# Attention layer: division, lower halves of output and input on VectorE, small group-norm steps on GpSimd, projections at ends of heads

## The chip, the cores and the metric

The kernel runs on one core of one Trainium2 chip. The time is device microseconds of that core for one execution of the whole program, and the number to beat is the median of several executions. Profiles come from one extra execution; its span runs from the first instruction to the last.

## The reference

The input is 16 images of 256 channels by 32 x 32 pixels, fp32. Two layers follow each other. The change touches the first alone, which is this:

```python
xn = group_norm(x, n_weight, n_bias)                  # 8 groups of 32 channels
qkv = jnp.einsum('oc,bcn->bon', qkv_w, xn_flat) + qkv_b[None, :, None]
qkv = qkv.reshape(B, 3, NH, dh, N)                    # NH = 4 heads, dh = 64, N = 1024
a = jax.nn.softmax(jnp.einsum('bhci,bhcj->bhij', q, k) * sc, axis=-1)
o = jnp.einsum('bhij,bhcj->bhci', a, v).reshape(B, Cc, N)
proj = jnp.einsum('oc,bcn->bon', p_w, o) + p_b[None, :, None]
return x + proj.reshape(B, Cc, H, W)
```

The second layer adds a 3 x 3 depthwise convolution, linear attention in windows and a two-layer MLP without a nonlinearity. It works on the output of the first and starts when the first has ended.

## The kernel before

Each engine has its own instruction list, written out by hand, and semaphores order them. TensorE's operands are of type fp32r, and a product that has to be exact is made of three: both operands are split into an upper and a lower part (`_u` and `_l`), and upper x upper, upper x lower and lower x upper are summed.

The first layer goes image by image. The first and the last image stand by themselves; the 14 between are one loop. An image has four heads `h` of eight steps `j`, and a step `(h, j)` handles 128 of the 1024 keys. In a step:

- TensorE makes `scores` (keys x queries, four matmuls of 512 columns), and two steps later `weigh`: the product of the values with the probabilities, six matmuls (four with the upper parts of the probabilities, `p_u`, then two with the lower parts, `p_l`), summed over the head in the tensor `av`, of which there is one.
- ScalarE takes the exponential (`p_f`) and rounds it (`p_u`).
- GpSimd makes `p_l = p_f - p_u` (L812).
- For the next head, TensorE makes the scores a second time the other way round (`row_scores`, L352; the list `MAX_AT` puts eight of them in steps 2, 2, 2, 3, 3, 4, 4, 5), VectorE takes their row maxima (L646), and at step 6 a transpose and `place_max` put these in the operands of the next head's scores.

Other work is strewn in at steps given by constants at the file's head: the products of q, k and v (`QK_AT`, `V_AT`), the group norm of the next image (`STATS_AT`, `GROUP_AT`, `RSTD_AT`, `AFFINE_AT`, `NORM_AT`), and the projection of a finished pair of heads (`PROJ_AT`, L304 with `pw`), which VectorE adds to the residual `yt` (L676, L679).

TensorE's results other than `av` rotate through three PSUM buffers (`slot`). `products0` lists every product of an image in order, and product k takes slot k mod 3; it waits until the reader of product k - 3 has freed it. So a reader that is late holds TensorE three products on, and an inserted product changes who waits for whom. Two more waits matter: the first `weigh` of a head (at step 2 of it) needs `av` copied out by VectorE (`copy_out`, L664) and its sums read by ScalarE (`log_sum`, L539), and ScalarE's `log_sum` of an even head waits until the division of the pair before is done (`o_n_ready`), since it overwrites `rec`.

When a pair of heads is done, `av` is divided by the row sums (`o_n = o_n * rec`, L820, GpSimd), rounded (`o_u`, L668, VectorE) and its lower part made (`o_l = o_n - o_u`, L824, GpSimd); the projection needs both. The normalised input goes the same way: `xn_u` and `xn_f` on ScalarE (L556, L563), `xn_l = xn_f - xn_u` on GpSimd (L830). The group norm's tensors of 128 x 2 elements (L705 to L735) are VectorE's.

Steps are named (head, step) below, and a row maximum "of step 2" is one of the three that `MAX_AT` puts there. The transition from head 0 to head 1 and that from head 2 to head 3 close a pair.

## Time and profile before

| | |
|---|---|
| median of 3 runs | 3011.1 us (3008.22 to 3012.47) |
| the profiled execution | 3013.95 us, span 3012.2 us |
| first layer | to about 2079 us of the span |
| second layer | from about 2083 us |
| busy, whole span | TensorE 88%, VectorE 64%, ScalarE 64%, GpSimd 62% |
| images 1 to 14 | 124.5 to 126.1 us each |

Busy time of TensorE is not a measure of its rate: matmuls overlap, so 0.4 us long ones start about 0.23 us apart. What is lost is seen in the waits and in the distances between starts.

### The profile page before, as it was taken

The numbers are of one execution on the slowest core, as the hardware profiler recorded it, in microseconds if no ns is written. First come the engines' busy times: TensorE is split into PE (matmuls) and PEld (weight loads), VectorE is DVE, ScalarE is ACT, GpSimd is POOL, SyncE is SP. The second block draws the span as 40 slices with busy tenths as digits, with TensorE's granted clock in tenths as the row PEclk, the third lists the DMA queues.
The fourth block names the chain that finished last, engine by engine and source line by source line (L and its number), as shares of the span: only waits on it lengthen the run. The fifth ranks groups of instructions, "written<-read, shape, count | busy, mean of one in ns | idle before, by whom it ended". The sixth has DMA issues, their size and how long they took to land. (4 is left out here: it accounts for less than half of the span.)

```text
span 3012.2 us, 36894 instructions
## 1 busy us (share of the span) xinstructions
PE 2654.4 (88%) x12136; PEld 2111.9 (70%) x12136; DVE 1916.4 (64%) x2013; ACT 1937.8 (64%) x2104; POOL 1856.7 (62%) x810
## 2 busy tenths in 40 slices
PE   4999999999999999999999999995698988989897
PEld 3777777777777777777777777774476777777676
DVE  3655646556465564655646556453788898888983
ACT  3666666666666666666666666663467677676764
POOL 2677677776777767777677776775235344453444
PEclk8999999999999999999999999997798989989899
DMA  3124222242222422224222242222010111101100
GB/s 98 43 65 111 70 63 70 64 110 70 63 70 65 109 70 63 70 60 114 70 63 70 61 112 70 49 70 83 15 43 29 42 42 42 42 28 42 42 29 29
DMA packets 56128, 189.35 MB, mean 63 GB/s; under 512 B 8083, under 2 KB 10390, under 8 KB 56086
## 3 DMA queue, kind: packets, MB, share of 16 engines
q1 hardware_dynamic: 56086, 188.80, 23.2%
q8 instruction: 25, 0.41, 0.1%
q14 instruction: 17, 0.14, 0.0%
HBM read 54.55 MB, written 33.55 MB: 29 GB/s over the span
## 5 line engine op out<-in xcount | busy, mean ns | idle before, releaser
L812 POOL TENSOR_TENSOR p_l<-p_f,p_u 128x1024 fp32r<-128x1024 f32 x512 | 1222.2, 2399 | 571.0 <-ACT p_u L531 568.8
L526 ACT ACTIVATE p_f<-slot 128x1024 f32<-128x1024 f32 x512 | 524.6, 1025 | 474.7 <-PE slot L379 471.4
L646 DVE TENSOR_REDUCE neg_max<-slot 128x1 f32<-128x1024 f32 x512 | 598.1, 1214 | 133.6 <-PE slot L352 132.9
L531 ACT CAST p_u<-p_f 128x1024 fp32r<-128x1024 f32 x512 | 537.6, 1050 | 16.2
L352 PE MATMUL slot<-key,qry 128*128 128x512 f32 x1024 | 315.7, 411 | 84.2 <-DVE yt L679 27.0
L398 PE MATMUL av<-p_l,v_on 128*128 128x512 f32 x1024 | 332.2, 406 | 43.4 <-POOL p_l L812 42.5
L377 PE MATMUL slot<-qry,key 128*128 128x512 f32 x1024 | 328.3, 402 | 14.8 <-DVEq L717 11.0
L393 PE MATMUL av<-p_u,v_on 128*128 128x512 f32 x1024 | 332.7, 406 | 5.2 <-DVE o_n L664 5.2
L1567 POOL TENSOR_SCALAR q_w<-q_w 128x1024 f32<-128x1024 f32 x32 | 88.4, 2765 | 403.0 <-ACT q_w L1247 403.0
L395 PE MATMUL av<-p_u,v_lo 128*128 128x512 f32 x1024 | 327.5, 401 | 0.0
L379 PE MATMUL slot<-qry,key 128*128 128x512 f32 x1024 | 321.9, 395 | 0.0
L352 PEld LDWEIGHTS slot<-key,qry 128*128 128x128 f32 x1024 | 183.4, 190 | 176.3 <-ACT p_f L526 39.0
L1373 DVE SCALAR_TENSOR_TENSOR conv<-y_pad,tap,conv 128x1024 f32<-128x1024 f32 x224 | 288.1, 1286 | 16.0 <-ACT conv L1212 11.2
L398 PEld LDWEIGHTS av<-p_l,v_on 128*128 128x128 f32 x1024 | 190.8, 191 | 110.1 <-POOL p_l L812 67.6
L377 PEld LDWEIGHTS slot<-qry,key 128*128 128x128 f32 x1024 | 191.8, 191 | 62.5 <-DVEq L717 11.6
L395 PEld LDWEIGHTS av<-p_u,v_lo 128*128 128x128 f32 x1024 | 195.7, 191 | 46.3
L379 PEld LDWEIGHTS slot<-qry,key 128*128 128x128 f32 x1024 | 194.7, 190 | 46.7
L393 PEld LDWEIGHTS av<-p_u,v_on 128*128 128x128 f32 x1024 | 183.6, 190 | 54.5 <-issue 10.1
L1144 PE MATMUL slot<-v,k_w 128*128 128x130 f32 x512 | 92.3, 347 | 117.5 <-ACT k_w L1281 117.5
L504 ACT ACTIVATE qk_u<-slot,vecs 128x1024 fp32r<-128x1024 f32 x64 | 71.4, 1116 | 170.2 <-PE slot L304 170.2
L664 DVE COPY o_n<-av 64x1024 f32<-64x1024 f32 x64 | 77.9, 1217 | 158.4 <-PE av L398 158.0
L1144 PEld LDWEIGHTS slot<-v,k_w 128*128 128x128 f32 x512 | 86.8, 257 | 120.9 <-ACT k_w L1281 119.6
(172 smaller groups left out, 5018.6 us busy)
## 6 DMA issues: line engine op xcount, KB each, us to landing
qry<-qk_u SPq DMA_DIRECT2D x128, 256.0 KB, 4.8
key<-qk_u SPq DMA_DIRECT2D x128, 256.0 KB, 4.7
xt<-in_x SPq DMA_DIRECT2D x16, 1024.0 KB, 7.0
yt<-in_x SPq DMA_DIRECT2D x16, 1024.0 KB, 4.9
key<-qk_l SPq DMA_DIRECT2D x64, 256.0 KB, 5.0
qry<-qk_l SPq DMA_DIRECT2D x64, 256.0 KB, 4.5
layer_out<-yt SPq DMA_DIRECT2D x16, 1024.0 KB, 4.8
y_in<-layer_out SPq DMA_DIRECT2D x16, 1024.0 KB, 4.9
```

The source lines that it names most:

```text
L352: mm = nc.tensor.matmul(out[:, n], qry1[:, h % HEADS0, i * P:(i + 1) * P], key1[:, h % HEADS0, n], start=True, stop=True)
L377: nc.tensor.matmul(out[:, n], key1[:, h, jj], qry1[:, h, n], start=True, stop=False)
L379: mm = nc.tensor.matmul(out[:, n], key2[:, s, jj], qry2[:, s, n], start=False, stop=True)
L393: nc.tensor.matmul(av[:, n], upper, p_u[:, r, n], start=(j == 0), stop=False)
L395: nc.tensor.matmul(av[:, n], lower, p_u[:, r, n], start=False, stop=False)
L398: mm = nc.tensor.matmul(av[:, n], upper, p_l[:, r, n], start=False, stop=(j == JT - 1))
L526: nc.scalar.activation(p_f[:, g % WHOLE_RING, :], src[:], ACT.Exp, scale=SCALE).then_inc(it.free, 1)
L531: nc.scalar.copy(p_u[:, g % RING, :], p_f[:, g % WHOLE_RING, :]).then_inc(p_u_ready, 1)
L646: nc.vector.tensor_reduce(neg_max[:, i:i + 1], src[:], AX.X, ALU.max, negate=True).then_inc(it.free, 1)
L812: nc.gpsimd.tensor_tensor(p_l[:, g % RING, :], p_f[:, g % WHOLE_RING, :], p_u[:, g % RING, :].bitcast(F32), ALU.subtract).then_inc(p_l_rea ...
L1144: mm = nc.tensor.matmul(o[:, at_:at_ + P + 2], k_w[:, n, t * P:(t + 1) * P], v, start=(i == 0), stop=(i == len(mine) - 1))
L1373: nc.vector.scalar_tensor_tensor(out=image_view(to), in0=y_pad[:, t, dy:dy + SIDE, dx:dx + SIDE], scalar=tap[:, t, 3 * dy + dx:3 * dy + dx ...
```

## The change

- The division (`divide`) and the lower part of the output (in `split_out`, with the rounding) go from GpSimd to VectorE. They stand at steps (0, 7) and (1, 0) for one pair and (2, 7) and (3, 0) for the other; before they stood at step 5 of heads 0 and 2.
- The lower part of the normalised input (`lower_normed`) goes from GpSimd to VectorE, at (2, 0) and (2, 2).
- Ten operations on 128 x 2 elements (`group_spread`, `group_affine`) go from VectorE to GpSimd. VectorE keeps the copy out of PSUM (`group_copy`) and `group_var`.
- The group norm's steps are later: statistics from (0, 3) to (0, 7), its two products from (0, 5) and (0, 7) to (1, 1) and (1, 3), the scales from (1, 0) and (1, 1) to (1, 4), ScalarE's passes from (1, 2) to (1, 5) to (1, 6) to (2, 1).
- The projections stand at (1, 6), (1, 7), (3, 6), (3, 7) instead of at steps 0 and 1 of the same heads.
- The transpose of the row maxima (`turn_max`) waits for the newest reader of each slot except the one that it takes itself.

```diff
@@ -35,10 +35,12 @@
 TURN_AT = 6
 V_AT = ((0, 0), (0, 1))
 QK_AT = {1: ((0, 4), (0, 6)), 0: ((2, 4), (2, 6))}
-STATS_AT, GROUP_AT, RSTD_AT, AFFINE_AT = (0, 3), ((0, 5), (0, 7)), (1, 0), (1, 1)
-NORM_AT = (((1, 2), (1, 3)), ((1, 4), (1, 5)))
-EMPTY_AT, RECIPROCAL_AT, OUT_AT = 1, 2, 5
-PROJ_AT = {1: ((3, 0), (3, 1)), 0: ((1, 0), (1, 1))}
+STATS_AT, GROUP_AT, RSTD_AT, AFFINE_AT = (0, 7), ((1, 1), (1, 3)), (1, 4), (1, 4)
+NORM_AT = (((1, 6), (1, 7)), ((2, 0), (2, 1)))
+LOWER_AT = ((2, 0), (2, 2))
+EMPTY_AT, RECIPROCAL_AT = 1, 2
+DIVIDE_AT, OUT_AT = {1: (2, 7), 0: (0, 7)}, {1: (3, 0), 0: (1, 0)}
+PROJ_AT = {1: ((3, 6), (3, 7)), 0: ((1, 6), (1, 7))}
...
-                for i in range(5, 8):
-                    it = sl["max", h, i]
+                newest = {sl.slot_of("max", h, i): sl["max", h, i] for i in range(JT)}
+                newest.pop(sl.slot_of("maxT", h), None)
+                for it in newest.values():
                     pe.wait_ge(it.free, it.filled)
...
-            def upper_out(pairs):
+            def divide(pairs):
+
+                dve.wait_ge(av_copied, 2 * pairs)
+                dve.wait_ge(rec_ready, pairs)
+                nc.vector.tensor_tensor(o_n[:], o_n[:], rec[:], ALU.mult).then_inc(o_n_ready, 1)
+
+            def split_out(pairs):
                 dve.wait_ge(o_n_ready, pairs)
                 nc.vector.tensor_copy(o_u[:], o_n[:]).then_inc(o_u_ready, 1)
+                dve.wait_ge(o_u_ready, pairs)
+                nc.vector.tensor_tensor(o_l[:], o_n[:], o_u[:].bitcast(F32), ALU.subtract).then_inc(o_l_ready, 1)
+
+            def lower_normed(images, t):
+
+                n = CT * (images - 1) + t
+                dve.wait_ge(xn_f_ready, n + 1)
+                nc.vector.tensor_tensor(xn_l[:, t, :], xn_f[:], xn_u[:, t, :].bitcast(F32),
+                                        ALU.subtract).then_inc(xn_l_ready, 1)
...
+            def group_copy(sl):
+
                 it = sl["group", False]
                 dve.wait_ge(it.full, it.filled)
                 src = it.tile
                 nc.vector.tensor_copy(gmean[:], src[:, 0:CT]).then_inc(it.free, 1)
-                it = sl["group", False]
-                dve.wait_ge(it.free, it.filled)
-                gn(nc.vector.tensor_tensor(dev[:], mv[:, :, 0], gmean[:], ALU.subtract))
-                dve.wait_ge(gn_made, n + 7)
-                gn(nc.vector.tensor_tensor(newton[:], dev[:], dev[:], ALU.mult))
-                dve.wait_ge(gn_made, n + 8)
-                gn(nc.vector.tensor_tensor(spread[:], newton[:], mv[:, :, 1], ALU.add))
...
-            def group_affine(images):
-
-                n = GN_OPS * (images - 1)
-                dve.wait_ge(rstd_ready, 2 * images)
-                gn(nc.vector.tensor_tensor(newton[:], rstd[:], rstd[:], ALU.mult))
-                dve.wait_ge(gn_made, n + 11)
...
-            group_affine(1)
+            lower_normed(1, 0)
+            lower_normed(1, 1)
...
-                            if (h, j) == AFFINE_AT:
-                                group_affine(b + 2)
+                            for t in range(CT):
+                                if (h, j) == LOWER_AT[t]:
+                                    lower_normed(b + 2, t)
...
-                        if j == OUT_AT and h % 2 == 0 and not (first and h == 0):
-                            upper_out(2 * b + h // 2)
+                        for pair in range(2):
+                            if not (first and pair == 0):
+                                if (h, j) == DIVIDE_AT[pair]:
+                                    divide(2 * b + pair)
+                                if (h, j) == OUT_AT[pair]:
+                                    split_out(2 * b + pair)
...
-            upper_out(2 * B)
+            divide(2 * B)
+            split_out(2 * B)
...
-            def divide(pairs):
-
-
-                pool.wait_ge(av_copied, 2 * pairs)
-                pool.wait_ge(rec_ready, pairs)
-                nc.gpsimd.tensor_tensor(o_n[:], o_n[:], rec[:], ALU.mult).then_inc(o_n_ready, 1)
...
-            def lower_out(pairs):
-                pool.wait_ge(o_u_ready, pairs)
-                nc.gpsimd.tensor_tensor(o_l[:], o_n[:], o_u[:].bitcast(F32), ALU.subtract).then_inc(o_l_ready, 1)
...
+            def group_spread(sl, images):
+
+                n = GN_OPS * (images - 1)
+                it = sl["group", False]
+                pool.wait_ge(it.free, it.filled)
+                nc.gpsimd.tensor_tensor(dev[:], mv[:, :, 0], gmean[:], ALU.subtract).then_inc(gn_made, 1)
...
+            def group_affine(images):
+
+                n = GN_OPS * (images - 1)
+                pool.wait_ge(rstd_ready, 2 * images)
+                nc.gpsimd.tensor_tensor(newton[:], rstd[:], rstd[:], ALU.mult).then_inc(gn_made, 1)
...
             def image(b, sl, first=False, last=False):
                 for h in range(HEADS0):
                     for j in range(JT):
                         lower_probs(b, sl, h, j)
-                        if j == OUT_AT and h % 2 == 0 and not (first and h == 0):
-                            divide(2 * b + h // 2)
-                            lower_out(2 * b + h // 2)
-                        for t in range(CT):
-                            if NORM_AT[t][1] == (h, j) and not last:
-                                lower_normed(b + 2, t)
+                        if not last:
+                            if (h, j) == GROUP_AT[0]:
+                                group_spread(sl, b + 2)
+                            if (h, j) == AFFINE_AT:
+                                group_affine(b + 2)
```

On VectorE, images of the loop, from the last group-norm product of head 0 to the first row maxima of head 1. Before (L668 rounds the output, L679 adds the projection):

```order
L646 TENSOR_REDUCE neg_max<-slot 128x1
L702 COPY gmean<-slot 128x2
L705 TENSOR_TENSOR dev<-mv,gmean 128x2
...
L668 CAST o_u<-o_n 128x1024
...
L628 SCALAR_TENSOR_TENSOR qk_l<-slot,vecs,qk_u 128x1024
...
L679 TENSOR_TENSOR yt<-slot,yt 128x1024
...
L735 TENSOR_TENSOR gn_c<-vecs,newton 128x2
...
L679 TENSOR_TENSOR yt<-slot,yt 128x1024
...
L664 COPY o_n<-av 64x1024
```

Now, at the same place (L676 divides, L680 and L682 are `split_out`, L722 is `group_copy`):

```order
L634 SCALAR_TENSOR_TENSOR qk_l<-slot,vecs,qk_u 128x1024
...
L711 BN_STATS stats<-xt 128x6 x4
...
L715 BN_AGGR mv<-stats 128x2 x2
...
L676 TENSOR_TENSOR o_n<-o_n,rec 128x1024
...
L680 CAST o_u<-o_n 128x1024
...
L682 TENSOR_TENSOR o_l<-o_n,o_u 128x1024
...
L722 COPY gmean<-slot 128x2
...
L670 COPY o_n<-av 64x1024
```

The statistics, the division and the whole split now stand between the last q/k work of head 0 and the copy that frees the group-norm product's slot.

On TensorE, same place, with the slots' numbers. Before, the second row product of step (1, 2) takes the slot of a projection:

```order
L304 MATMUL slot1<-o_u,pw_l 128x512
L377 MATMUL slot2<-qry1,key1 128x512 [waits slot_free2]
...
L352 MATMUL slot0<-key1,qry1 128x512 [waits slot_free0]
L352 MATMUL slot0<-key1,qry1 128x512
L352 MATMUL slot1<-key1,qry1 128x512 [waits slot_free1]
```

Now it takes the slot of the first group-norm product:

```order
L319 MATMUL slot1<-mv,group_mean 128x2 [waits slot_free1,gn_made]
L383 MATMUL slot2<-qry1,key1 128x512 [waits slot_free2]
...
L357 MATMUL slot0<-key1,qry1 128x512 [waits slot_free0]
L357 MATMUL slot0<-key1,qry1 128x512
L357 MATMUL slot1<-key1,qry1 128x512 [waits slot_free1]
```

Its release moved from L679 to `group_copy`.

On ScalarE, from (1, 7) to (2, 2), now (L532 exponential, L537 rounding, L545 `log_sum`, L562 and L569 the passes over the input). Before, both passes of each half stood in head 1, and none of them in head 2:

```order
L532 ACTIVATE p_f<-slot 128x1024
L537 CAST p_u<-p_f 128x1024
L562 ACTIVATE xn_u<-xt,gn_c,gn_a 128x1024
...
L532 ACTIVATE p_f<-slot 128x1024
L537 CAST p_u<-p_f 128x1024
...
L545 ACTIVATE rec<-av 64x1024
...
L569 ACTIVATE xn_f<-xt,gn_c,gn_a 128x1024
...
L532 ACTIVATE p_f<-slot 128x1024
```

Two of the four passes now stand between the exponentials of steps (2, 0), (2, 1) and (2, 2).

## Rows read from the trace of the kernel before

**Rows 1.** The page's costliest groups, three of them: xcount | busy us, mean ns | idle before
```profile
L812 POOL TENSOR_TENSOR p_l<-p_f,p_u 128x1024 fp32r<-128x1024 f32 x512 | 1222.2, 2399 | 571.0 <-ACT p_u L531 568.8
L526 ACT ACTIVATE p_f<-slot 128x1024 f32<-128x1024 f32 x512 | 524.6, 1025 | 474.7 <-PE slot L379 471.4
L646 DVE TENSOR_REDUCE neg_max<-slot 128x1 f32<-128x1024 f32 x512 | 598.1, 1214 | 133.6 <-PE slot L352 132.9
```

**Rows 2.** Busy time by stretch, heads 0 to 3 of image 7: stretch, length, engines, PEclk, DMA
```profile
938.40:975.76 37.36, 35.11 (x174) 28.20 (x174) 24.40 (x26) 22.60 (x23) 22.96 (x10) 1.00 0.07 15
975.76:1005.33 29.57, 27.56 (x111) 21.18 (x110) 18.36 (x19) 22.35 (x24) 22.18 (x11) 0.94 0.59 158
1005.33:1036.72 31.39, 28.68 (x123) 22.21 (x122) 15.07 (x13) 20.67 (x20) 24.10 (x12) 1.00 0.08 17
1036.72:1064.47 27.75, 26.25 (x112) 19.95 (x111) 14.15 (x12) 17.64 (x17) 21.22 (x10) 1.00 0.53 132
```

**Rows 3.** Waits of TensorE in image 7, in part: total us, times, longest
```profile
PE av L398 <- POOL p_l L812: 2.8, 2, 1.6
PE slot L352 <- DVE yt L679: 1.9, 1, 1.9
PE slot L352 <- ACT p_f L526: 1.1, 1, 1.1
PE slot L377 <- DVEq L717: 0.8, 1, 0.8
```

**Rows 4.** Timeline of TensorE in head 2: start, length, instruction
```profile
1011.10 0.62 PE L379 MATMUL slot<-qry,key 128*128 128x512 f32 x2
1011.56 1.08 PE L352 MATMUL slot<-key,qry 128*128 128x512 f32 x4
```

**Rows 5.** Timeline of GpSimd and VectorE in head 0 of image 7
```profile
966.18 2.41 POOL L812 TENSOR_TENSOR p_l<-p_f,p_u 128x1024 fp32r<-128x1024 f32 x1 [3.64 <-ACT p_u L531]
966.66 1.95 DVE L705 TENSOR_TENSOR dev<-mv,gmean 128x2 f32<-128x2 f32 x1
968.54 2.41 POOL L820 TENSOR_TENSOR o_n<-o_n,rec 128x1024 f32<-128x1024 f32 x1
968.64 2.33 DVE L707 TENSOR_TENSOR newton<-dev 128x2 f32<-128x2 f32 x1
```

**Rows 6.** Timeline of the same two engines in the second layer, two places
```profile
2153.75 2.34 POOL L1573 TENSOR_TENSOR q_w<-q_f,q_w 128x1024 f32<-128x1024 f32 x1
2153.76 2.39 DVE L1419 TENSOR_SCALAR knw<-knw 128x72 f32<-128x72 f32 x1
...
2954.45 2.56 DVE L1424 TENSOR_TENSOR k_w<-k_in,knw 128x2304 f32<-128x2304 f32 x1
...
2955.26 3.98 POOL L1573 TENSOR_TENSOR q_w<-q_f,q_w 128x1024 f32<-128x1024 f32 x1
```

**Rows 7.** Timeline of VectorE, three single instructions
```profile
11.28 1.76 DVE L742 TENSOR_TENSOR qkv_l<-p_f,qkv_u 128x1536 fp32r<-128x1536 f32 x1
...
914.85 1.29 DVE L676 SCALAR_TENSOR_TENSOR yt<-slot,out_bias,yt 128x1024 f32<-128x1024 f32 x1 [4.48 <-PE slot L304]
...
971.08 0.69 DVE L668 CAST o_u<-o_n 128x1024 fp32r<-128x1024 f32 x1
```

**Rows 8.** Timeline at the end of head 0: TensorE starts (0, 7), ScalarE, VectorE's statistics
```profile
971.11 0.63 PE L377 MATMUL slot<-qry,key 128*128 128x512 f32 x2
...
973.37 1.04 ACT L531 CAST p_u<-p_f 128x1024 fp32r<-128x1024 f32 x1
...
956.91 2.46 DVE L690 BATCH_NORM_STATS2 stats<-xt 128x6 f32<-128x512 f32 x4
```

**Rows 9.** Timeline of ScalarE, one pass over the input
```profile
999.81 1.24 ACT L563 ACTIVATE xn_f<-xt,gn_c,gn_a 128x1024 f32<-128x1024 f32 x1
```

**Rows 10.** Busy time of a stretch behind the 1.9 us wait, columns as in rows 2
```profile
987.30:990.60 3.30, 3.30 (x9) 2.53 (x9) 3.01 (x3) 0.00 (x0) 0.83 (x1) 0.51 0.86 325
```

**Rows 11.** GpSimd's groups of the whole span, the nearest to a small operation
```profile
L1548 POOL TENSOR_SCALAR_AFFINE_SELECT cut_mask<-cut_mask 128x1 f32<-128x1 f32 x5 | 0.9, 185 | 0.7
```

More of the change, by code:

```diff
@@ L826, in lower_normed @@
-            def lower_normed(images, t):
-                n = CT * (images - 1) + t
-                pool.wait_ge(xn_f_ready, n + 1)
-                nc.gpsimd.tensor_tensor(xn_l[:, t, :], xn_f[:], xn_u[:, t, :].bitcast(F32),
-                                        ALU.subtract).then_inc(xn_l_ready, 1)
+            def group_spread(sl, images):
[3 more added lines that the diff above has]
+                nc.gpsimd.tensor_tensor(dev[:], mv[:, :, 0], gmean[:], ALU.subtract).then_inc(gn_made, 1)
+                pool.wait_ge(gn_made, n + 7)
+                nc.gpsimd.tensor_tensor(newton[:], dev[:], dev[:], ALU.mult).then_inc(gn_made, 1)
+                pool.wait_ge(gn_made, n + 8)
+                nc.gpsimd.tensor_tensor(spread[:], newton[:], mv[:, :, 1], ALU.add).then_inc(gn_made, 1)
@@ L856, in _ @@
             pool.sem_inc(v_ones, 1)
-            lower_normed(1, 0)
-            lower_normed(1, 1)
             pool.wait_ge(bias_made, 1)
```

36 lines of the change are left out of this document (19 added, 17 removed).

## The prediction

> **What bounds the kernel now.** I read the page first, then a table of busy time by head, then TensorE's waits in one image, then timelines at each wait. The change touches the first layer alone, so everything is worked out for one image of the loop and taken 14 times. An image takes 126.1 us, its heads 37.4, 29.6, 31.4 and 27.8 [rows 2]. TensorE's own work is less: two matmuls of 512 columns start 0.465 us apart [rows 4], so a `scores` is 0.93, a `weigh` 1.40, a row product 0.465, a q or k product 2.8, a projection 1.4 us, and a bare step 2.33. The code gives 96 matmuls to each head, 48 more (q, k and the values) to head 0, 24 to head 2, 12 to heads 1 and 3: 480 x 0.2325 = 111.6 us. So TensorE is the bound, and 14.5 us an image are lost around its waits. Four of these matter here [rows 3]: for `p_l` (GpSimd has just done the division or the input's lower part, 2.4 us each), for the projection's addition on VectorE (1.9 us), for an exponential (1.1 us) and for `group_var` (0.8 us). The 1.9 us wait has a tail: behind it the granted clock stands at 0.51, the 1.2 GHz level, for 3.3 us [rows 10]. In that stretch 9 matmuls start instead of 14, which costs 1.7 us. Every resumed product also costs 0.1 us more than the wait.
>
> **What the moved operations do to each other.** GpSimd's six operations take 2.40 us each [rows 1], VectorE's five of them with two SBUF operands 1.2 us (1.76 us for 1536 elements [rows 7], so 1.22 for 1024; the rounding is 0.69 [rows 7] and was VectorE's before). By length alone the change frees GpSimd of 14.4 us an image and costs VectorE 7.3. But the rows show what it costs when both engines are at work. `dev` and `newton`, two operands in SBUF and two elements, take 1.95 and 2.33 us; they end when GpSimd's running subtraction or division does (968.59 and 970.95) [rows 5]. The first ended although the division already stood next in GpSimd's list, so the one that waits gets in between two. A one-operand TENSOR_SCALAR waited too, 2.39 us until GpSimd's end, and GpSimd waits the other way: 3.98 us instead of 2.4 when it starts in VectorE's 2.56 us multiplication and ends 2.2 us behind it [rows 6]. So I take it that a VectorE operation with two SBUF operands, or the rounding, and a GpSimd subtraction exclude each other, and that they alternate, since each of VectorE's three (divide, round, subtract) waits for its predecessor's result and lets GpSimd in. In the kernel before, the large ones never met.
>
> The Trainium skill ("GPSIMD Engine Reference", Engine selection) says that elementwise work belongs on VectorE, about twice as fast; by that alone the result is the first rival below. It also says ("SBUF — State Buffer", two separate sides) that the two engines share a port pair as an exclusive lock held for a whole instruction, which speaks against this change; rows 5 and 6 agree, and the sum below goes by them.
>
> **Head 0 to head 1.** Clock T starts with `scores` (0, 7), at 971.11 in image 7 [rows 8]. TensorE would start `scores` (1, 2) at 7.3 and its row products at 8.2, 8.7, 9.1.
> - ScalarE: `p_u` of (0, 7) is ready at 3.3 [rows 8], that of (1, 0) at 5.6, of (1, 1) at 8.0; GpSimd subtracts (0, 7) from 3.4 to 5.8.
> - VectorE: q/k lower part until 2.6, statistics 2.8 us (2.46 [rows 8] and the two aggregates), so the division is asked for at 5.45, starts at 5.8, ends at 6.95. GpSimd then has (1, 0) until 9.25. Rounding 9.25 to 9.9. GpSimd (1, 1) until 12.1. Subtraction until 13.2. `group_copy` 13.4, `copy_out` 13.4 to 14.6.
> - TensorE: the second row product of (1, 2) needs `group_copy`'s slot: it waits from 8.65 to 13.5, 4.85 us. Then 0.25 for `copy_out` before `weigh`, 0.55 for a row maximum, 0.2 for resuming: 5.85. The 1.9 us wait there before (2.1 by the starts) goes, the clock's fall stays. Head 1: **+3.75**.
>
> **Head 2 to head 3.** No statistics: the division fits at 2.7 to 3.9 before GpSimd's (2, 7) (to 6.15; needed at 6.5). Rounding to 6.75, GpSimd to 9.05, subtraction to 10.15, `copy_out` 10.2 to 11.4. TensorE waits 1.2 for an exponential behind `log_sum`, 0.9 for `copy_out`, 0.6 for a maximum, 0.2 resuming: 2.9. Gone are the shorter wait for `p_l` (1.2 [rows 3], 1.5 by the starts with its resuming) and 0.7 for slots of the projection, read off the starts there. Head 3: **+0.7**.
>
> **Head 1 to head 2.** The second halves of the input's passes now stand on ScalarE between short steps. From the end of `scores` (2, 0), 0.93 after that step's start: exponential from 1.2, rounding, pass 1.24 [rows 9], exponential, rounding, `log_sum` 1.0, pass 1.24, exponential of (2, 2) from 8.8 to 9.8. Each exponential is 1.03 and each rounding 1.05. TensorE wants that slot at 6.5: a wait of 3.3, where it was 1.1 (1.3 by the starts): +2.0. `lower_normed` of (2, 2) waits for GpSimd's subtraction until 13.35 and delays two maxima: +0.5. The longer wait for `p_l` goes (1.6 [rows 3], 1.86 by the starts). Sum +0.6. A wait of 3.3 us should bring the clock down as the one of 1.9 does; 1.7 less what later waits absorb, 1.2. Head 2: **+1.8**.
>
> **Head 0.** The wait for `group_var` goes (0.8 [rows 3], 0.9 with its resuming), and a late `p_l` of 0.3 with it: -1.2. The last addition of the projection, now at (3, 7), holds the slot of the first values product: 0.3 latency and 1.29 [rows 7] against 0.93 of `scores`, +0.7. Head 0: **-0.5**.
>
> **Terms at nothing.** The ten small operations on GpSimd: nothing here shows a two-element TENSOR_TENSOR there; between 0.1 and 0.5 us each, I take 0.2, nearest the 185 ns of an affine select [rows 11]. Seven in a row at (1, 4) are 1.6 us (0.7 to 3.5), hidden by the two projections' 2.8 us in the steps behind; without them they would eat the 1.3 us that `p_l` of step 5 has in hand. `turn_max` waits for less, and what it waited for was done. The stores and loads of `yt` follow the projection to the head's end; SyncE has until (3, 6) to reload it. The first layer's start and tail: two subtractions before it and two operations after it, each 1.15 us shorter, -4 with the small ones' extra. The first and last image: half the terms, of both signs, +-3.
>
> **Sum.** -0.5 + 3.75 + 1.8 + 0.7 = 5.75 an image, x 14 = 80, less 4: 76 us on the profiled execution's 3014, 3090; that execution is 3 us over the median of the runs, so **3087 us**, with 3055 (no second fall of the clock, one wait absorbed) to 3125 (falls twice as long, also in head 3) as this case's own range.
>
> **Rivals.**
> 1. Faster: VectorE's large operations do not wait for GpSimd, so that only the lengths of rows 1 and 7 count. Then head 1's split ends at 8.7, its waits are 1.2 and no clock falls: -2.6; head 3 -0.9; head 2 +1.8; head 0 -0.5: -2.2 x 14 - 4 = -35, **2976 us**. For it: every wait of this kind that the first layer shows is of a two-element operation. Against: rows 6, where 2304 elements did hold GpSimd.
> 2. Faster, less: VectorE keeps the port through its three operations instead of alternating. Split ends at 8.9, `p_l` of (1, 0) comes 0.7 late: about -1.1 an image, **2992 us**. Against: each of the three waits for a semaphore, during which GpSimd stands ready.
> 3. No change: alternation holds, but GpSimd has gaps, so one of the waits (2.4 us) falls away in head 1 and with it the second fall: about +1 an image at most, **3005 to 3030**. The plan turns slower from the point where `group_copy` ends later than 10.8 us after T.
> 4. The plan does not do what it says: `p_l`, pushed back by six operations of VectorE (8.5 us an image), becomes what TensorE waits for. The slack I read is 1.3 us at least outside the transitions and 0.1 at (2, 7). Alone it would add 1 to 2 us an image over rival 1: **2990 to 3005**.
>
> **Chances.** Forecast 0.68; rivals 1, 2 and 4 together 0.22; rival 3 0.10. The range over all: 2985 to 3125; below it most of rival 1 (0.12) and above it 0.05 are left out. A measurement of this kernel tells 0.2%, 6 us, from nothing. Slower by more 0.74, within 0.05, faster by more 0.21.
>
> **What will show it.** In the profile after: the division, the rounding and the lower part on VectorE with means near 1.4, 3.0 and 3.4 us instead of 1.2, 0.7 and 1.2; TensorE waiting for `group_copy` 4 to 5 us once an image, for the exponential 3.3 us once; waits for `p_l` near nothing; heads of about 36.9, 33.3, 33.2 and 28.5 us; the clock at 0.5 twice an image. If VectorE's three last 3.1 us together, the forecast is wrong and rival 1 holds; if the split's end is right but TensorE waits elsewhere, my reading of the slots is.

## The result and the profile after

Four runs of the changed kernel took 3063.7 us in the median (3055.1 to 3066.0), beside 3011.8 us for the kernel before on the same chip. The ratio is 1.017, with a 95% interval of 1.0147 to 1.0192: slower by 52 us, where 76 were forecast. The profiled execution took 3061.9 us, its span is 3060.0.

The busy time by head of image 7 answers to [rows 2], with the same columns: PE, PEld, DVE, ACT and POOL busy, the granted clock, the share of the DMA engines, GB/s. The starts of head 0's first exponentials bound the image.

```profile
958.60:995.50 36.90, 35.11 (x171) 28.12 (x172) 17.81 (x17) 22.66 (x23) 17.83 (x9) 1.00 0.07 14
995.50:1027.40 31.90, 28.21 (x115) 21.96 (x114) 23.27 (x22) 20.20 (x22) 23.63 (x19) 0.89 0.37 82
1027.40:1060.40 33.00, 29.93 (x123) 23.49 (x122) 19.49 (x16) 22.81 (x22) 17.65 (x9) 0.95 0.24 79
1060.40:1088.30 27.90, 25.64 (x109) 19.67 (x107) 20.32 (x15) 17.68 (x18) 22.19 (x9) 1.00 0.53 132
```

GpSimd fell from 90.5 to 81.3 us in these four rows, and the image still grew from 126.1 to 129.7 us. Over all 14 images of the loop the mean went from 125.65 to 129.68, by heads -0.5, +2.6, +1.75 and +0.1 us. The clock column names the two heads that pay: 0.89 and 0.95. The 14 images make 56 us; the start, image 0 and the tail give 9 back.

What TensorE waits for in that image (total us, times, longest) answers to [rows 3]:

```profile
PE slot L357 <- DMA key<-qk_l: 3.5, 2, 1.8
PE slot L357 <- ACT p_f L532: 3.1, 1, 3.1
PE slot L357 <- DVE gmean L722: 2.0, 1, 2.0
PE slot L357 <- DVE v_lo L644: 1.0, 1, 1.0
PE slot L357 <- DVE neg_max L652: 0.6, 2, 0.4
PE slot L309 <- DVE yt L697: 0.4, 1, 0.4
```

The waits for `p_l`, for the addition in (1,2) and for `group_var` are gone, as forecast. The exponential is there, 3.1 us for the 3.3 forecast. The first row was in no part of the forecast. (`v_lo` is the lower part of the values; TensorE waited the same 1.0 us for it in the kernel before.)

The transition from head 0 to head 1, VectorE's and then GpSimd's timeline (start, length, instruction, idle time before it and what ended it; `scores` (0,7) starts at 991.93):

```profile
994.57 2.46 DVE L711 BATCH_NORM_STATS2 stats<-xt 128x6 f32<-128x512 f32 x4
997.18 0.28 DVE L715 BATCH_NORM_AGGREGATE mv<-stats 128x2 f32<-128x12 f32 x2 [0.16 <-DVE stats L711]
997.39 1.42 DVE L676 TENSOR_TENSOR o_n<-o_n,rec 128x1024 f32<-128x1024 f32 x1
998.84 2.75 DVE L680 CAST o_u<-o_n 128x1024 fp32r<-128x1024 f32 x1
1001.63 3.27 DVE L682 TENSOR_TENSOR o_l<-o_n,o_u 128x1024 fp32r<-128x1024 f32 x1
1004.83 0.15 DVE L722 COPY gmean<-slot 128x2 f32<-128x2 f32 x1
1004.94 1.22 DVE L670 COPY o_n<-av 64x1024 f32<-64x1024 f32 x1
...
995.32 8.51 POOL L813 TENSOR_TENSOR p_l<-p_f,p_u 128x1024 fp32r<-128x1024 f32 x3 [2.98 <-ACT p_u L537]
1005.05 0.20 POOL L821 TENSOR_TENSOR dev<-mv,gmean 128x2 f32<-128x2 f32 x1 [1.23 <-DVE gmean L722]
```

The rounding of 1024 elements takes 2.75 us where the kernel before had 0.69 [rows 7]. The three subtractions of GpSimd take 8.51 us where three alone take 7.2 [rows 1]: both engines pay. TensorE's timeline shows the two waits that this makes, one behind the other:

```profile
1001.87 1.14 PE L357 MATMUL slot<-key,qry 128*128 128x512 f32 x2 [1.68 <-DMA key<-qk_l]
1005.03 1.22 PE L357 MATMUL slot<-key,qry 128*128 128x512 f32 x2 [2.01 <-DVE gmean L722]
```

### The profile page after: what moved, and what is told of

The parts are those of the page before. It is cut to its first block and busy times, and to the rows that moved or that the text cites. A ratio compares the mean times of both kernels' runs of the same rounds, so it can differ in the third digit from the quotient of the medians.

```text
span 3060.0 us, 36804 instructions
## 1 busy us (share of the span) xinstructions
PE 2678.5 (88%) x12136; PEld 2143.2 (70%) x12136; DVE 2059.0 (67%) x1949; ACT 1938.1 (63%) x2104; POOL 1708.4 (56%) x874
## 5 line engine op out<-in xcount | busy, mean ns | idle before, releaser
L813 POOL TENSOR_TENSOR p_l<-p_f,p_u 128x1024 fp32r<-128x1024 f32 x512 | 1270.1, 2489 | 758.2 <-ACT p_u L537 758.1
L532 ACT ACTIVATE p_f<-slot 128x1024 f32<-128x1024 f32 x512 | 524.3, 1024 | 512.2 <-PE slot L385 506.0
L537 ACT CAST p_u<-p_f 128x1024 fp32r<-128x1024 f32 x512 | 538.0, 1051 | 16.2
L357 PE MATMUL slot<-key,qry 128*128 128x512 f32 x1024 | 331.8, 434 | 168.9 <-DMA key<-qk_l 65.0
L357 PEld LDWEIGHTS slot<-key,qry 128*128 128x128 f32 x1024 | 193.3, 201 | 263.4 <-ACT p_f L532 63.4
L399 PE MATMUL av<-p_u,v_on 128*128 128x512 f32 x1024 | 340.3, 415 | 0.7 <-DVE o_n L670 0.7
L401 PE MATMUL av<-p_u,v_lo 128*128 128x512 f32 x1024 | 334.9, 409 | 0.0
L634 DVE SCALAR_TENSOR_TENSOR qk_l<-slot,vecs,qk_u 128x1024 fp32r<-128x1024 f32 x64 | 82.2, 1284 | 247.1 <-ACT qk_u L510 247.1
L404 PEld LDWEIGHTS av<-p_l,v_on 128*128 128x128 f32 x1024 | 199.2, 195 | 51.1 <-POOL p_l L813 1.8
L399 PEld LDWEIGHTS av<-p_u,v_on 128*128 128x128 f32 x1024 | 192.2, 197 | 47.5 <-issue 3.1
```

The source lines that it names most:

```text
L357: mm = nc.tensor.matmul(out[:, n], qry1[:, h % HEADS0, i * P:(i + 1) * P], key1[:, h % HEADS0, n], start=True, stop=True)
L399: nc.tensor.matmul(av[:, n], upper, p_u[:, r, n], start=(j == 0), stop=False)
L401: nc.tensor.matmul(av[:, n], lower, p_u[:, r, n], start=False, stop=False)
L404: mm = nc.tensor.matmul(av[:, n], upper, p_l[:, r, n], start=False, stop=(j == JT - 1))
L532: nc.scalar.activation(p_f[:, g % WHOLE_RING, :], src[:], ACT.Exp, scale=SCALE).then_inc(it.free, 1)
L537: nc.scalar.copy(p_u[:, g % RING, :], p_f[:, g % WHOLE_RING, :]).then_inc(p_u_ready, 1)
```

## The experiments

Each was timed beside the kernel before on the same chip, and a ratio is to that kernel's time. Heads are means of the 14 images of the loop, or image 7 where one image is named.

**1. Is it GpSimd that stretches VectorE's operations?**

```diff
-                nc.gpsimd.tensor_tensor(p_l[:, g % RING, :], ...
+                n = slice(0, 2 if (h, j) in SHORT else 2 * HALF)
+                nc.gpsimd.tensor_tensor(p_l[:, g % RING, n], ...
+SHORT = ((0, 7), (1, 0), (1, 1), (2, 7), (3, 0), (3, 1))
```

> The kernel after, in which GpSimd's subtraction p_l is cut to 2 of its 1024 columns in six of an image's 32 steps: (0,7), (1,0), (1,1), (2,7), (3,0), (3,1). The rest of p_l keeps what stood there, so that part of the result is left out; the six instructions, their semaphores and TensorE's work stay. Theory (VectorE's division, rounding and lower part stretch because they exclude GpSimd's subtraction): they take 1.2, 0.7 to 0.8 and 1.2 us there, 3.2 together instead of 7.4 to 7.9; the split ends 8.7 us after T, TensorE's wait for group_copy (2.0) goes, the one for the DMAs of key (1.7) stays, and head 1 falls from 31.9 to 28 to 29.1 us; head 3 falls by 0 to 0.5. 3 to 4.4 us an image: 3003 to 3022 us. Rival (these forms are slow by themselves on VectorE, or wait for something else than GpSimd): they keep 1.3, 2.75 and 3.3 us, and the time stays at 3058 to 3068 us.

Measured: 3008.8 us, ratio 0.9983 (0.9972 to 0.9994), 55 us under the kernel after. VectorE's timeline in head 1 of this kernel:

```profile
976.01 1.22 DVE L677 TENSOR_TENSOR o_n<-o_n,rec 128x1024 f32<-128x1024 f32 x1
977.26 0.69 DVE L681 CAST o_u<-o_n 128x1024 fp32r<-128x1024 f32 x1
977.99 1.22 DVE L683 TENSOR_TENSOR o_l<-o_n,o_u 128x1024 fp32r<-128x1024 f32 x1
```

and GpSimd's, the two-column subtractions beside them:

```profile
976.26 1.02 POOL L815 TENSOR_TENSOR p_l<-p_f,p_u 128x2 fp32r<-128x2 f32 x1 [2.13 <-ACT p_u L538]
978.58 0.69 POOL L815 TENSOR_TENSOR p_l<-p_f,p_u 128x2 fp32r<-128x2 f32 x1 [1.30 <-ACT p_u L538]
```

The forms are as fast as their length says once GpSimd's long instruction is away: 3.1 us together in place of 7.4. And the exclusion works both ways: GpSimd's two-element subtractions end at 977.28 and 979.27, within 0.1 us of the ends of the division and of the lower part. The wait for `group_copy` is gone. The one for the DMAs stays at 1.8 to 1.9 us, and head 1 is 28.5 us (31.9 after). The theory holds; the kernel after has no wait for `p_l` that the short subtractions could have removed besides. The images differ in where the clock falls besides head 2: in seven of the 14 in head 1 (29.2 us, head 3 27.5), in five in head 3 (27.8 and 28.9), in two in neither (27.8 and 27.5). So one fall costs about 1.4 us here.

This kernel also puts a price on the first rival. Without any stretching the plan was to take 2976 us; it takes 3009, about the time of the kernel before, since the wait for the DMAs and that for the exponential stay.

**2. Is head 2's loss ScalarE's passes?**

```diff
-NORM_AT = (((1, 6), (1, 7)), ((2, 0), (2, 1)))
-LOWER_AT = ((2, 0), (2, 2))
+NORM_AT = (((1, 5), (1, 6)), ((1, 7), (2, 0)))
+LOWER_AT = ((1, 7), (2, 1))
```

> The kernel after with the input's passes one to two steps earlier: NORM_AT (1,5) (1,6) (1,7) (2,0) in place of (1,6) (1,7) (2,0) (2,1), LOWER_AT (1,7), (2,1) in place of (2,0), (2,2). Theory (head 2's loss is ScalarE's: two passes of 1.24 us and log_sum between short steps make the exponential of (2,2) late, and the idle time brings the clock down): TensorE's wait of 3.07 us in head 2 falls to 1.3 to 2.0, and if it falls under 2 the clock stays up there; head 2 goes from 33.0 to 30 to 32 us, head 1 gets 0 to 0.8 dearer. 1 to 2.5 us an image: 3028 to 3050 us. Rival (the wait is the place of log_sum and the lower part on VectorE, not the passes): head 2 stays within 0.3 us of 33.0, 3058 to 3068 us.

Measured: 3062.3 us, the same as after. The waits of image 7:

```profile
PE slot L357 <- DMA key<-qk_l: 3.6, 2, 1.8
PE slot L357 <- DVE gmean L722: 2.4, 1, 2.4
PE slot L357 <- ACT p_f L532: 2.1, 1, 2.1
```

The wait for the exponential did fall, from 3.1 to 2.1, and head 2 from 33.0 to 31.9 us. But head 3 grew from 27.9 to 28.9: its own wait for the DMAs, 1.85 us in both kernels, is now followed by 3.4 us of half clock in all 14 images, and in none of the kernel after. The place of the passes is confirmed as the cause of the wait. The time forecast (3028 to 3050 us) missed, because what one head gained the clock took in the next; that the time lies in the rival's range says nothing for the rival, which had head 2 unchanged.

**3. The division and the output's lower half on VectorE in the kernel before, in their old place.**

```diff
-                            upper_out(2 * b + h // 2)
+                            split_out(2 * b + h // 2)
```

(`split_out` is here the division, the rounding and the subtraction on VectorE, and GpSimd's `divide` and `lower_out` are gone.)

> The kernel before with one part of the change alone: the division and the output's lower half on VectorE, at their old steps (0,5) and (2,5), nothing else moved. Theory (exclusion by GpSimd's subtraction wherever they stand): the three take 1.4, 2.8 and 3.3 us, 7.5 in a row, on VectorE; the waits for p_l after them go (1.6 and 1.2 us in image 7), but the placing of the maxima at (0,6) and (2,6) and the lower parts of q and k come up to 5 us later and TensorE waits for them 1 to 2 us twice: -1 to +2 us an image, 2998 to 3045 us. Rival (only the lengths count, GpSimd freed of 9.6 us an image): the three take 3.1 us together, 2970 to 2990 us.

Measured: 3031.0 us, ratio 1.0049 (1.0034 to 1.0065), inside the theory's range, though the three do not take the 1.4, 2.8 and 3.3 us of the theory but 2.2, 2.7 and 1.3 on the mean: here the lower part mostly meets no subtraction. In image 7 TensorE waits 2.0 and 1.7 us for the placing of the maxima:

```profile
PE slot L314 <- DVE qry L654: 2.0, 1, 2.0
PE slot L377 <- DVE qry L654: 1.7, 1, 1.7
```

Head 3 is 1.5 us shorter (its `p_l` wait is gone), head 1 about 2; heads 0 and 2 are 3 and 1.5 longer. The change of engine alone, for the division and the output's lower half, is thus a small loss.

**4. The same two back on GpSimd, in the new place.**

```diff
-                nc.vector.tensor_tensor(o_n[:], o_n[:], rec[:], ALU.mult).then_inc(o_n_ready, 1)
+                nc.gpsimd.tensor_tensor(o_n[:], o_n[:], rec[:], ALU.mult).then_inc(o_n_ready, 1)
...
-                nc.vector.tensor_tensor(o_l[:], o_n[:], o_u[:].bitcast(F32), ALU.subtract).then_inc(o_l_ready, 1)
+                nc.gpsimd.tensor_tensor(o_l[:], o_n[:], o_u[:].bitcast(F32), ALU.subtract).then_inc(o_l_ready, 1)
```

> The kernel after with the division and the output's lower half back on GpSimd, but at the new steps (0,7)/(1,0) and (2,7)/(3,0), all else as after. Theory (the place between the heads costs on either engine, since copy_out and the next head's first p_l stand behind the pair): GpSimd does p_l of (0,7), the division, p_l of (1,0) and (1,1), the lower half in 2.4 us each, so that copy_out begins about 15.4 us after T instead of 13.0 and p_l of (1,0) comes 1 to 2 us late; TensorE's waits of 3.7 us there become 5 to 7, head 3 gets 1 to 3 us dearer: +2 to +5 us an image, 3090 to 3135 us. Rival (it is VectorE that makes it slow: without its three stretched operations there is no contention): the waits in head 1 fall to 1.7 us, 3005 to 3040 us.

Measured: 3170.0 us, ratio 1.0509 (1.0488 to 1.0531), slower than the theory's upper end. GpSimd's timeline between heads 0 and 1:

```profile
1044.84 2.40 POOL L809 TENSOR_TENSOR o_n<-o_n,rec 128x1024 f32<-128x1024 f32 x1
1047.19 2.36 POOL L802 TENSOR_TENSOR p_l<-p_f,p_u 128x1024 fp32r<-128x1024 f32 x1
1050.17 2.36 POOL L813 TENSOR_TENSOR o_l<-o_n,o_u 128x1024 fp32r<-128x1024 f32 x1 [0.63 <-DVE o_u L674]
```

`copy_out`, behind the last of them, starts at 1052.57, 13.5 us after `scores` (0,7), and TensorE waits 2.25 us for it in head 1 and 2.9 in head 3, where 10.2 us of half clock follow: head 3 is 33.6 us on the mean. With all the moves of the change in place, VectorE is thus the better engine for the two by 106 us, exclusion or not: taking the work off GpSimd was not the mistake.

**5. Do the two waits in (1,2) add up?**

```diff
-QK_AT = {1: ((0, 4), (0, 6)), 0: ((2, 4), (2, 6))}
+QK_AT = {1: ((0, 3), (0, 5)), 0: ((2, 4), (2, 6))}
```

> The kernel after with the products of the second pair's q and k one step earlier, at (0,3) and (0,5) in place of (0,4) and (0,6), so that the lower half and the eight DMAs that copy the rows of heads 2 and 3 start 2.3 us earlier. Theory (in (1,2) two things come late, the DMAs of key by 1.7 us and, until 13.1 us after T, the slot that group_copy frees; only the later counts): the wait for the DMAs goes and the one for group_copy grows by as much, from 2.0 to 3.7 or more; head 1 stays at 31.5 to 32.2 us, heads 0, 2 and 3 within 0.5: 3050 to 3072 us. Rival (each wait counts by itself): head 1 loses the 1.7 us and one of its two stretches at half clock, 3010 to 3035 us.

Measured: 3107.1 us, 43 over the kernel after, a miss for both. The waits of its image 7:

```profile
PE slot L357 <- DVE gmean L722: 4.4, 1, 4.4
...
PE slot L357 <- DMA key<-qk_l: 1.8, 1, 1.8
PE slot L357 <- DVE qk_l L634: 1.1, 1, 1.1
```

The point at issue came out as the theory has it: the wait for the DMAs in head 1 went into the one for `group_copy`, 4.4 us, and did not shorten the head. It is the surroundings that I mispriced. Head 0 is 1.6 us longer, since the product at (0,5) leads to a wait of 1.1 us for VectorE's lower part. Head 1 is 0.7 longer: its 6.8 us of half clock began 1.4 us ahead of the resumed product, and in the kernel after 3.0 us ahead, so that more of it falls on work. Head 3 has a fall of the clock as in experiment 2.

**6. The projections alone at the ends of the heads, in the kernel before.**

```diff
-PROJ_AT = {1: ((3, 0), (3, 1)), 0: ((1, 0), (1, 1))}
+PROJ_AT = {1: ((3, 6), (3, 7)), 0: ((1, 6), (1, 7))}
```

> The kernel before with the projections alone at the ends of the heads, (1,6) (1,7) and (3,6) (3,7). Theory (the wait of 1.9 us for the projection's addition covers the DMAs of key, which land about 9.8 us after T when row product 0 could start at 8.2 without the projections' 2.8 us of work before it): the wait for the addition goes and one of 1.5 to 2.0 us for the DMAs takes its place in (1,2), with the same fall of the clock, and in (3,2) another of 1.9; head 1 stays within 0.5 of 29.6, head 3 within 0.5 of 27.8, head 0 gets 0.3 to 0.7 dearer: 3008 to 3030 us. Rival (the removed wait is a gain): 2.1 and 1.7 us an image less, 2960 to 2990 us.

Measured: 3071.6 us, ratio 1.0192 (1.0175 to 1.0209): this small part alone costs as much as the whole change, and neither the theory nor the rival foresaw it. The wait for the DMAs is there (0.93 us in head 1, 0.96 in head 3), but behind it stands one of 4.5 us, for `copy_out`, L664. VectorE's timeline ahead of it, and GpSimd's beside it:

```profile
1003.63 0.75 DVE L723 TENSOR_TENSOR newton<-rstd 128x2 f32<-128x2 f32 x1 [3.83 <-ACT rstd L551]
1004.41 2.32 DVE L725 TENSOR_TENSOR dev<-newton,gvar 128x2 f32<-128x2 f32 x1
1006.77 2.32 DVE L727 TENSOR_SCALAR newton<-dev 128x2 f32<-128x2 f32 x1
1009.12 0.16 DVE L729 TENSOR_TENSOR dev<-newton,rstd 128x2 f32<-128x2 f32 x1
1009.32 2.22 DVE L731 TENSOR_TENSOR gn_a<-dev,vecs 128x2 f32<-128x2 f32 x1
...
1011.98 1.22 DVE L664 COPY o_n<-av 64x1024 f32<-64x1024 f32 x1
...
999.61 11.91 POOL L812 TENSOR_TENSOR p_l<-p_f,p_u 128x1024 fp32r<-128x1024 f32 x5
```

Two-element operations take 0.16 us or 2.2 to 2.3: the long ones begin while GpSimd's subtractions run back to back, and the seven of `group_affine` last 8.3 us. In the kernel before, where the projections stand in these steps, GpSimd pauses for 0.7 us after its subtraction that ends at 981.3, and four of the seven fall into that pause with 0.16 us each.

**7. The same with q and k of the second pair earlier.**

This kernel and number 9 also have the changed wait of `turn_max`; number 6 does not.

```diff
-QK_AT = {1: ((0, 4), (0, 6)), 0: ((2, 4), (2, 6))}
+QK_AT = {1: ((0, 3), (0, 5)), 0: ((2, 4), (2, 6))}
```

> As before_projections_late, with the products of the second pair's q and k at (0,3) and (0,5) besides. Theory (now neither the addition nor the DMAs are late in head 1, and VectorE holds no long operation there): head 1 falls by 1.5 to 3.8 us to 26 to 28, its stretch at half clock goes; head 3 keeps its wait of 1.9 us: 2965 to 2995 us. Rival (p_l, late by GpSimd's division of (0,5), or the maxima take their place): head 1 stays over 29, 3005 to 3025 us.

Measured: 3119.6 us, ratio 1.0353, a miss of the same origin: the wait for the DMAs in head 1 is gone, the 4.5 us for `copy_out` stay, head 1 is 33.9 us, and head 0 is 3.3 us longer than in number 6: the earlier product pushes VectorE's work back, and in image 7 TensorE waits there 1.5 us for the copy of a group-norm product, 1.1 for a lower part and 0.8 more for maxima.

**8. The ten small operations alone on GpSimd, in the kernel before.**

```diff
-                gn(nc.vector.tensor_tensor(dev[:], mv[:, :, 0], gmean[:], ALU.subtract))
+                nc.gpsimd.tensor_tensor(dev[:], mv[:, :, 0], gmean[:], ALU.subtract).then_inc(gn_made, 1)
...
-                gn(nc.vector.tensor_tensor(gn_c[:], gnb, newton[:], ALU.subtract))
+                nc.gpsimd.tensor_tensor(gn_c[:], gnb, newton[:], ALU.subtract).then_inc(gn_made, 1)
```

> The kernel before with the ten small group-norm operations on GpSimd alone, in their old steps. Theory (they cost 0.2 us each there and wait for nothing, while on VectorE two of them waited 1.95 and 2.33 us for GpSimd's long ones): TensorE's wait for group_var (0.8 us) goes or falls under 0.3, unless the three at (0,5) stand behind p_l and get to it late; head 0 37.4 to 36.3 to 37.0; p_l of the steps behind (1,1) is 1.5 us later, which adds 0 to 0.5 to its waits: 2995 to 3015 us. Rival (in GpSimd's list they stand behind subtractions of 2.4 us each and are late by one or two of them): the product of the second group waits 1 to 3 us more: 3020 to 3045 us.

Measured: 2976.4 us, ratio 0.9873 (0.9857 to 0.989), better than the theory's lower end and for another reason. Head 0 is not shorter (38.0 us), since the wait for `group_var` stays at 1.0 us. Head 1 is 26.5 us, 2.8 less: its wait of 1.9 us for the addition is gone, and the half clock behind it. In the kernel before, the second of the two additions stood behind the small operations of `group_affine`. The rows there, VectorE's timeline of the kernel before:

```profile
982.16 2.27 DVE L733 TENSOR_TENSOR newton<-gmean,gn_a 128x2 f32<-128x2 f32 x1
984.47 0.16 DVE L735 TENSOR_TENSOR gn_c<-vecs,newton 128x2 f32<-128x2 f32 x1
984.57 1.23 DVE L679 TENSOR_TENSOR yt<-slot,yt 128x1024 f32<-128x1024 f32 x1
```

A two-element multiplication waited 2.1 us for GpSimd, and TensorE waited 1.9 for what stood behind it [rows 3].

**9. Both, numbers 6 and 8.**

The edits of 6 and 8 together.

> The kernel before with two parts of the change: the ten small group-norm operations on GpSimd, and the projections at the ends of the heads. Theory (the 4.5 us that TensorE waited for copy_out with the projections alone were the small operations on VectorE, five of which waited for GpSimd's subtractions one after the other; what the late projections cost besides is the DMAs of key, 9.8 us after T, which nothing covers now): no wait for copy_out over 0.5 us in (1,2), one of 1.5 to 2.0 for the DMAs there, with a stretch at half clock in some images or all; against the kernel with the small operations moved alone, head 1 goes from 26.5 to 28.2 to 30, head 0 gets 0.2 to 0.6 dearer, heads 2 and 3 stay within 0.5: 3000 to 3040 us. Rival (the late projections cost by themselves, wherever the small operations are): copy_out is waited for by 3 us or more, over 3050 us.

Measured: 2983.1 us, ratio 0.9899 (0.9882 to 0.9915). No wait for `copy_out` is left. The 4.5 us of number 6 were the small operations. The wait for the DMAs, in image 7,

```profile
PE slot L355 <- DMA key<-qk_l: 1.9, 2, 1.0
```

is 0.93 us in head 1 and as much in head 3, shorter than I had worked out, and no clock falls behind it: the time lies under the forecast range.

**10. The kernel after with the group-norm chain back in its old steps.**

```diff
-STATS_AT, GROUP_AT, RSTD_AT, AFFINE_AT = (0, 7), ((1, 1), (1, 3)), (1, 4), (1, 4)
-NORM_AT = (((1, 6), (1, 7)), ((2, 0), (2, 1)))
-LOWER_AT = ((2, 0), (2, 2))
+STATS_AT, GROUP_AT, RSTD_AT, AFFINE_AT = (0, 3), ((0, 5), (0, 7)), (1, 0), (1, 1)
+NORM_AT = (((1, 2), (1, 3)), ((1, 4), (1, 5)))
+LOWER_AT = ((1, 3), (1, 5))
```

> The kernel after with the group-norm chain back in its old steps: statistics (0,3), the two group products (0,5) and (0,7), the small steps (1,0) and (1,1), ScalarE's passes (1,2) to (1,5), the input's lower parts on VectorE at (1,3) and (1,5); engines, projections and the split of the output stay as after. Theory (with no statistics ahead of it the split begins 2.4 us earlier, group_copy no longer stands behind it, and what is late in (1,2) is the DMAs of key, until 9.9 us after T, then copy_out by up to 1 us; head 2 has no passes): the three split operations still take 1.3, 2.8 and 1.2 to 3.3 us; the wait for group_copy goes, head 1 31.9 to 28.5 to 30.5, head 2 33.0 to 29.5 to 31: 2975 to 3015 us. Rival (the loss of head 1 is the split's place behind (0,7), whatever stands ahead of it): head 1 stays within 1 us of 31.9, 3035 to 3060 us.

Measured: 2986.9 us, ratio 0.991 (0.9893 to 0.9926), inside the theory's range. VectorE between heads 0 and 1 (`scores` (0,7) started at 959.21):

```profile
962.33 1.23 DVE L676 TENSOR_TENSOR o_n<-o_n,rec 128x1024 f32<-128x1024 f32 x1 [0.31 <-DVE gvar L728]
963.59 2.78 DVE L680 CAST o_u<-o_n 128x1024 fp32r<-128x1024 f32 x1
966.40 3.29 DVE L682 TENSOR_TENSOR o_l<-o_n,o_u 128x1024 fp32r<-128x1024 f32 x1
969.73 1.22 DVE L670 COPY o_n<-av 64x1024 f32<-64x1024 f32 x1
```

The exclusion is all there, 2.78 and 3.29 us, and between the heads it costs TensorE 0.34 us, its wait for `copy_out`; the wait for the DMAs ahead of it is 1.26. It costs more further on, where row maxima stand behind the split and behind the input's lower parts (2.39 us each):

```profile
PE slot L357 <- DVE neg_max L652: 1.8, 3, 1.2
```

Head 1 is 29.4 us (31.9 in the kernel after, but 27.2 in number 9, where GpSimd does this work), head 2 29.6 (33.0), head 0 0.6 longer. Head 3 is 0.6 longer on the mean: in eight of the 14 images the clock falls behind its wait for the DMAs (28.9 us), in the others not (27.8).

**11 and 12. What the parts are worth without the moves.** Number 11 is number 8 with the input's lower parts on VectorE in their old steps; number 12 puts the division there besides:

```diff
+                dve.wait_ge(rec_ready, pairs)
+                nc.vector.tensor_tensor(o_n[:], o_n[:], rec[:], ALU.mult).then_inc(o_n_ready, 1)
                 dve.wait_ge(o_n_ready, pairs)
                 nc.vector.tensor_copy(o_u[:], o_n[:]).then_inc(o_u_ready, 1)
```

> The kernel before with the small group-norm operations on GpSimd and the input's lower parts on VectorE, all in their old steps. Theory (GpSimd has 4.8 us less in head 1, so the wait of 1.13 us for p_l in head 2 goes; on VectorE the two cost 1.2 to 3.4 us each where it has room): head 2 goes from 30.9 to 29.5 to 30.2, head 1 stays within 0.5 of 26.5: 2955 to 2972 us. Rival (exclusion costs what it frees: maxima behind the two lower parts come late): no gain, 2970 to 2990 us.

> As small_and_normed, with the division on VectorE besides, at its old steps (0,5) and (2,5); the rounding stays on VectorE, the output's lower half on GpSimd. Theory (GpSimd's burden there falls from 4.8 to 2.4 us, and the wait of 1.24 us for p_l in (3,0) goes; VectorE has 1.4 to 2.3 and 2.7 us where it had 0.7 and a wait, less than the 7 us that made the placing of the maxima late when all three stood there): head 3 goes from 27.75 to 26.3 to 27, heads 0 and 2 stay within 0.5: 2935 to 2955 us. Rival (the rounding now waits for GpSimd too and place_max comes late as with all three): TensorE waits 0.5 to 1.5 us for it at (0,7) and (2,7), 2955 to 2985 us.

Measured: 2958.6 us for number 11, ratio 0.9819 (0.9803 to 0.9836), inside its theory's range, and 2915.9 us for number 12, ratio 0.9679 (0.9663 to 0.9695), 19 us under the range of its own: 96 us less than the kernel before, 148 less than after. In number 11 the `p_l` wait of head 2 is gone, and head 1 gets 0.8 us dearer. In number 12 the other `p_l` wait is gone too, and, not foreseen, the 1.0 us for `group_var` in head 0: the rounding had stood idle behind GpSimd's division and held up VectorE's list. VectorE's and GpSimd's timelines at (0,5):

```profile
920.29 3.13 DVE L669 TENSOR_TENSOR o_n<-o_n,rec 128x1024 f32<-128x1024 f32 x1
923.45 0.69 DVE L671 CAST o_u<-o_n 128x1024 fp32r<-128x1024 f32 x1
...
922.29 1.17 POOL L810 TENSOR_TENSOR dev<-mv,gmean 128x2 f32<-128x2 f32 x1
923.54 0.65 POOL L812 TENSOR_TENSOR newton<-dev 128x2 f32<-128x2 f32 x1
```

The division waits once for a subtraction. Then GpSimd has only two-element operations and a lower half that needs the rounding, so the rounding meets nothing long: 0.69 us. What is left of TensorE's waits in its image 7 is 1.1 us for the exponential, 1.0 for `v_lo`, 0.8 for maxima in three parts, and 0.2 twice.

**The parts in a row.** Each line adds to the one above; the last is the kernel after. The price of a part depends on its place in such a row: the late projections cost 60 us alone and 7 behind the small operations. The new wait of `turn_max` was not run alone; it comes in with number 9, and TensorE waits for no maximum at the transpose in image 7 of the kernel before or after.

| kernel | median us | us an image | heads 0 to 3 |
|---|---|---|---|
| before | 3012 | 125.65 | 37.4, 29.3, 31.3, 27.7 |
| + small operations on GpSimd (8) | 2976 | 123.17 | 38.0, 26.5, 30.9, 27.7 |
| + projections late (9) | 2983 | 123.59 | 38.7, 27.2, 29.5, 28.1 |
| + division and lower halves on VectorE, split between heads (10) | 2987 | 124.86 | 37.5, 29.4, 29.6, 28.4 |
| + group-norm chain late (after) | 3064 | 129.68 | 36.9, 31.9, 33.0, 27.9 |

## Why the prediction came out as it did

The direction, the stretching of both engines' operations and the two heads that pay were right. The sum was 24 us too large, and it lacked a wait, a cause and an order of importance. Of the heads' 5.75 us an image 3.95 came, which is 25 us over 14 images; the start and the tail gave 9 us back where 4 were forecast.

- **Exclusion of the two engines.** Forecast means 1.4, 3.0 and 3.4 us. The kernel after has 1.31, 2.71 and 3.22, and number 1 shows the cause. What the Trainium skill says ("SBUF — State Buffer", two separate sides), an exclusive lock held for a whole instruction, agrees with the 2.75 and 0.69 us of one and the same rounding. (The prediction speaks of five operations with two SBUF operands; its 7.3 us are the six that moved.)
- **Head 0, -0.5.** Measured -0.5. The values product waits 0.45 us for the addition, 0.6 by its start, for the 0.7 forecast.
- **Head 1, +3.75.** Measured +2.6. `group_copy` was forecast to end 13.4 us after T and TensorE to resume at 13.5; it ended at 13.05 and the product started at 13.1. The single wait of 4.85 us came as two, 1.68 for the DMAs and 2.01 for `group_copy`: I had left out when the rows of heads 2 and 3 arrive, which the projections and their wait had covered. Numbers 1 and 5 settle what this omission was worth: nothing while `group_copy` is later, 1.8 us once it is not. The term that was mis-sized is the one behind the wait, 1.0 us for `copy_out`, a maximum and resuming. In the half-clock stretch that follows, the resumed products start 0.43 us apart instead of 0.23, `copy_out` and the maxima catch up, and neither wait appears. I had counted the slow clock and the late work both, one behind the other. Without that 1.0 and the 0.4 us by which TensorE resumed earlier, 3.75 is 2.35, what image 7 shows (29.6 to 31.95). The mean is 2.6, because in three of the 14 images of the kernel before the clock does not fall and the head takes 28.6 us; I had taken image 7 for all. The forecast that this head's fall of the clock stays was right. In ten of the 14 images it is longer, 6.8 us for 3.4, but those heads take only 0.1 us more than the other four: the first half falls on the wait.
- **Head 2, +1.8.** Measured +1.75. The exponential is waited for 3.07 us (3.3 forecast) and the `p_l` wait is gone. The half clock is there, and in 3.4 us 9 matmuls start where 14.6 would at full clock: 1.3 us by that count, and 1.65 by the distance of ten starts (3.98 us for 2.33). The forecast had 1.2, out of a price of 1.7 for a whole fall that its own count of 9 matmuls for 14 does not give (1.2); number 1 gives 1.4. The 0.5 us for maxima behind `lower_normed` did not come: VectorE had finished it and stood idle for 0.5 us before the next maximum, since TensorE had been slow. So the close hit of this head is in part luck: a term that did not come makes up for a fall of the clock that was taken too cheap.

```profile
1036.10:1039.50 3.40, 3.40 (x9) 2.63 (x9) 2.48 (x2) 1.79 (x2) 2.38 (x1) 0.50 0.88 242
```

- **Head 3, +0.7.** Measured +0.1. The split ended 9.9 us after the start of (2,7), 10.15 forecast, but the wait of 1.85 us for the DMAs comes ahead of the three that I had added up (exponential, `copy_out`, a maximum) and covers all but 0.3 us of them.
- **Small operations at nothing.** 0.19 to 0.20 us each, as taken, and for `p_l` they cost nothing. But this was half of the account. What they cost on VectorE was never asked, though [rows 5] had two of them at 1.95 and 2.33 us. I had put the 1.9 us wait down to the projection's addition and its going down to the late projections. Numbers 6 and 8 show that it belongs to the small operation ahead of the addition: moving them alone gives 35 us, moving the projections alone costs 60. In the forecast's sum the error cancels, since both parts are in the change.
- **The Trainium skill's advice on the engine** ("GPSIMD Engine Reference", Engine selection: elementwise work to VectorE). Number 4 against the kernel after, 3170 and 3064 us, says that in this place it holds by 106 us in spite of the exclusion. Number 12 against 11 says 43 us for the division alone in its old place, though it takes 3.0 us there. Number 3 says the opposite: division and lower half together in that place, with the small operations still on VectorE, cost 19 us.
- **The rivals.** Rival 1 (large operations don't wait) and rival 2 (VectorE keeps its turn) fall by the lengths above, and rival 1's 2976 us was too low besides, by number 1's 3009. Rival 3 gave the point from which the plan turns slower, `group_copy` later than 10.8 us after T. Number 10, in which `group_copy` is out of that row, bears out that direction: the same exclusion, 77 us less. Rival 4 did not happen: no wait for `p_l` is left.

Which part costs most was not in the forecast as such. By the table the late group-norm chain costs 77 us, more than the whole difference, for two reasons: it puts 2.8 us of statistics ahead of the split and `group_copy` behind it (head 1, 2.5 us an image), and ScalarE's passes between short steps (head 2, 3.5 us); heads 0 and 3 are 0.6 us shorter each. The other parts together are a gain of 25 us. The 77 us and the 55 of number 1 do not add: both hold the same wait for `group_copy`, which needs the chain's place and the exclusion together.

One thing stays open: why one wait of 1.85 us for the DMAs in head 3 is followed by half clock in all or nearly all images of numbers 2 and 5, in five of number 1 and in eight of number 10, and not in the kernel after. The wait and the work ahead of it look alike in all five traces.

## What to carry to other kernels

When a wait ends on an instruction, read what stood just ahead of it on its engine: a two-element operation stretched from 0.16 to 2.3 us may be what held it, and moving that is cheaper than moving the work. Two engines that exclude each other may both be used where one of them has nothing long to do or waits for the other anyway; an operation that releases a slot or a buffer does not belong behind such a stretch. When a stall is removed or added, list what comes late next, the DMAs too, and take the latest, not the sum; and count the slow clock behind a wait and the late work behind it only once.
